# Delta rule in chunks: block inverse merged by 32x32 products between projections, solved rows turned back, output gating moved behind the forming of the next head

### What does this kernel compute?

```python
def short_conv(x, w):                       # 4 taps, causal
    xp = jnp.pad(x, ((0, 0), (K - 1, 0), (0, 0)))
    y = xp[:, 0:T, :] * w[:, 0]
    for i in range(1, K):
        y = y + xp[:, i:i + T, :] * w[:, i]
    return jax.nn.silu(y)

def per_head(qh, kh, vh, gh, bh):           # S is 128 x 32
    def step(S, inp):
        qt, kt, vt, gt, bt = inp
        S = S * jnp.exp(gt)
        delta = (vt - kt @ S) * bt
        S = S + kt[:, None] * delta[None, :]
        return (S, qt @ S)

q = l2norm(short_conv(hidden_states @ Wq, conv_wq))
k = l2norm(short_conv(hidden_states @ Wk, conv_wk))
o = gated_delta_rule(q, k, v, g, beta)
o_n = o * jax.lax.rsqrt(jnp.mean(o * o, axis=-1, keepdims=True) + NORM_EPS) * norm_w
o_n = o_n * jax.nn.silu(gg)
```

### What was edited?

- The merge to 64x64 used 32 full 128x128 products and 16 transposes (of 32-bit numbers). It now uses 80 products of 32x32, and writes its results in the same tiles `L` and `U` in which the blocks arrive, without separate `L32` and `U32`.
- The transfers are regrouped. The blocks that level 2 needs come first, the rest later (`rest_back`), and all of them are now issued behind the sending of the next head's blocks. The transposed copy of the blocks is made by ScalarE (`turn_blocks`) and no longer by GpSimd, and the two sign changes are gone.
- In each chunk the state's products with keys and queries are one set of matmuls with 32 columns of weights, whose result is copied and turned back; so is the solution `eps`, which takes one more copy on ScalarE (`keep_eps`) and one more transpose (`turn_eps`) on the recurrence's path.
- Projections 0 and 1 of a head move from `recur` into `turn`, around level 2; in `recur` the remaining six are placed as halves in the first three chunks.
- On VectorE `gate_out` moves behind the forming, next to `finish`; a convolution (`convolve(q + 1, 0)`) follows ahead of `keep_l`; `scan_decays` moves from the first chunk to the end of the last.

```diff
--- before.py
+++ after.py
...
-        U32, L32, X2 = (kept.wide[:].rearrange("p (n t c) -> p n t c", n=3, t=TILES)[:, n, :, :] for n in range(3))
-        U, L = sb("U", [P, TILES, P]), sb("L", [P, TILES, P])
...
         R = sb("R", [P, BATCH, D_V])
         S, S_decayed = sb("S", [P, BATCH, D_V]), sb("S_decayed", [P, BATCH, D_V])
...
-        o, oqT, fqT = sb("o", [P, TILES, D_V]), sb("oqT", [P, P]), sb("fqT", [P, P])
+        o, oqT, fqT, epsT = sb("o", [P, TILES, D_V]), sb("oqT", [P, P]), sb("fqT", [P, 2 * P]), sb("epsT", [P, P])
...
+            def load_blocks(n):
                 sp.wait_ge(blk_out, 16 * NB * (n + 1))
...
+            def exchange(n, m):
+                sp.wait_ge(subst, STEPS * (n + 1))
+                if n:
+                    sp.wait_ge(rest_back, 48 * n)
+                sp.dma_start(u_blk.rearrange("j c s t -> (j c) (s t)"), blk[:].rearrange("p s t -> p (s t)")).then_inc(u_out, 16)
                 sp.wait_ge(turned_l, n + 1)
...
-                sp.dma_start(u_blk.rearrange("j c s t -> (j c) (s t)"), blk[:].rearrange("p s t -> p (s t)")).then_inc(u_out, 16)
+                if m < D_H:
+                    spread_blocks(m)
+                if n:
+                    sp.wait_ge(solved, CH * n)
+                else:
+                    sp.wait_ge(zeroed, 2)
+
+                def back(tile, blocks, j, done):
+                    sp.dma_start(tile[q4[j], :, q4[j]], blocks[j, :, :, :].rearrange("c s t -> s c t")).then_inc(done, 16)
+
                 sp.wait_ge(l_out, 16 * n + 16)
...
                 sp.sem_inc(sp_carrier)
-                for j in range(NB):
-                    r = slice(BLK * j, BLK * (j + 1))
-                    sp.dma_start(L32[r, :, r], l_blk[j, :, :, :].rearrange("c s t -> s c t")).then_inc(l_back, 16)
+                back(L, l_blk, 0, l_back)
+                back(L, l_blk, 2, l_back)
                 sp.wait_ge(u_out, 16 * n + 16)
-                for j in range(NB):
-                    r = slice(BLK * j, BLK * (j + 1))
-                    sp.dma_start(U32[r, :, r], u_blk[j, :, :, :].rearrange("c s t -> s c t")).then_inc(u_back, 16)
+                back(U, u_blk, 1, u_back)
+                back(U, u_blk, 3, u_back)
+                if m < D_H:
+                    load_blocks(m)
+                back(L, l_blk, 1, rest_back)
+                back(U, u_blk, 2, rest_back)
+                back(U, u_blk, 0, rest_back)
...
+            def turn_eps(n, c):
+                pe.wait_ge(epsT_ready, CH * n + c + 1)
+                nc.tensor.transpose(LB[1][:, 1, :], epsT[:], ident[:]).then_inc(eps_turned, 1)
...
             def level2_x(n, i):
+                b = ORDER[i]
                 if i == 0:
-                    pe.wait_ge(l_back, 16 * NB * (n + 1))
+                    pe.wait_ge(l_back, 32 * (n + 1))
                 pe.wait_ge(k_ready, BATCH * n + i + 1)
-                times(ORDER[i], AT[:, n % 2, :, :], L32).then_inc(x2, 1)
-
-            def level2_l(n, i):
+                for c in range(CH):
+                    for j in (0, 2):
+                        last = nc.tensor.matmul(LB[b][q4[j + 1], c, q4[j]], AT[q4[j], n % 2, b * CH + c, q4[j + 1]], L[q4[j], b * CH + c, q4[j]], start=True, stop=True)
+                last.then_inc(x2, 1)
+
+            def level2_lu(n, i):
+                b = ORDER[i]
                 if i == 0:
-                    pe.wait_ge(u_back, 16 * NB * (n + 1))
+                    pe.wait_ge(u_back, 32 * (n + 1))
                 pe.wait_ge(x2_e, BATCH * n + i + 1)
-                times(ORDER[i], U32, X2).then_inc(l2, 1)
-
-            def level2_u(n):
+                pe.sem_inc(carrier)
+                for c in range(CH):
+                    last = nc.tensor.matmul(LB[b][q4[1], c, q4[0]], U[q4[1], b * CH + c, q4[1]], X2[q4[1], b * CH + c, q4[0]], start=True, stop=True)
+                last.then_inc(l2, 1)
+                for c in range(CH):
+                    for j in (0, 2):
+                        last = nc.tensor.matmul(LB[b][q4[j], c, q4[j + 1]], X2[q4[j + 1], b * CH + c, q4[j]], U[q4[j + 1], b * CH + c, q4[j + 1]], start=True, stop=True)
+                last.then_inc(u2, 1)
+
+            def level3(n):
+                pe.wait_ge(rest_back, 48 * (n + 1))
                 for i, b in enumerate(ORDER):
                     pe.wait_ge(l2_e, BATCH * n + i + 1)
-                    for c in range(CH):
-                        last = nc.tensor.transpose(LB[b][:, c, :], L[:, b * CH + c, :], ident[:])
...
-                for i, b in enumerate(ORDER):
-                    pe.wait_ge(u2_e, BATCH * n + i + 1)
...
             def turn(m, q):
-                if 0 <= m < D_H:
-                    turn_keys(m, ORDER[:3])
+                invert, form, ahead = 0 <= m < D_H, q < D_H, q + 1 < D_H
+                if invert:
+                    if m == 0:
+                        turn_keys(m, ORDER[:2])
+                    turn_keys(m, ORDER[2:3])
+                if form:
+                    sum_squares(q, 1)
                 if 1 <= m:
                     turn_out(m - 1, CH - 1)
-                if q < D_H:
+                if form:
                     correlate(q, 0)
-                    sum_squares(q, 1)
                     correlate(q, 1)
-                if 0 <= m < D_H:
+                    turn_sums(q, 1)
+                if invert:
                     turn_keys(m, ORDER[3:])
-                if q < D_H:
-                    turn_sums(q, 1)
+                if form:
                     for f in range(2, 8):
                         correlate(q, f)
-                if 0 <= m < D_H:
+                if ahead:
+                    project(q + 1, 0)
+                    project_half(q + 1, 1, 0)
+                if invert:
                     for i in range(BATCH):
                         level2_x(m, i)
+                if ahead:
+                    project_half(q + 1, 1, 1)
+                if invert:
                     for i in range(BATCH):
-                        level2_l(m, i)
-                    level2_u(m)
+                        level2_lu(m, i)
                     level3(m)
             def prepare(n):
-                for f in range(8):
+                for f in range(2 if n else 0, 8):
                     project(n, f)
...
                     if c:
                         pe.wait_ge(s_ready, (CH - 1) * n + c)
-                        for b in range(BATCH):
...
-                        last.then_inc(from_k, 1)
                         if (CH - 1) * n + c > 1:
                             pe.wait_ge(fs_ready, (CH - 1) * n + c - 1)
                         for b in range(BATCH):
-                            last = nc.tensor.matmul(DB[32 * b:32 * b + 32, 0:P], S[:, b, :], kq[:, n % KQ_BUFS, 1, b, c * P:(c + 1) * P], start=True, stop=True)
+                            last = nc.tensor.matmul(DB[32 * b:32 * b + 32, 0:2 * P], S[:, b, :], kq[:, n % KQ_BUFS, :, b, c * P:(c + 1) * P], start=True, stop=True)
                         last.then_inc(from_q, 1)
                         turn_out(n, c - 1)
-                    if ahead:
-                        project(n + 2, 2 * c)
+                    if fill:
+                        project_half(n + 2, 2 * c + 2, 0)
+                    if c == CH - 1 and n + 1 < D_H:
+                        turn_keys(n + 1, ORDER[:1])
                     if c:
                         turn_past(n, c)
+                    if fill:
+                        project_half(n + 2, 2 * c + 2, 1)
+                    if c == CH - 1:
+                        if n + 1 < D_H:
+                            turn_keys(n + 1, ORDER[1:2])
+                        if ahead:
+                            turn_sums(n + 2, 0)
                     pe.wait_ge(r_ready, CH * n + c + 1)
                     for b in range(BATCH):
-                        last = nc.tensor.matmul(LB[1][:, b, 0:D_V], U[:, b * CH + c, :], R[:, b, :], start=True, stop=True)
+                        last = nc.tensor.matmul(LB[1][32 * b:32 * b + 32, 0, :], R[:, b, :], U[:, b * CH + c, :], start=True, stop=True)
                     last.then_inc(solved, 1)
-                    if ahead:
-                        project(n + 2, 2 * c + 1)
+                    if fill:
+                        project_half(n + 2, 2 * c + 3, 0)
+                    turn_eps(n, c)
+                    if fill:
...
+
+            def keep_eps(n, c):
+                act.wait_ge(solved, CH * n + c + 1)
+                if CH * n + c:
+                    act.wait_ge(eps_turned, CH * n + c)
+                nc.scalar.activation(epsT[:], LB[1][:, 0, :], ACT.Copy).then_inc(epsT_ready, 1)
...
-                if n == 0 and i == 0:
-                    act.wait_ge(zeroed, 3)
-                cut(X2[:, rows[b], :], LB[b], q4[1], q4[0], sign=-1.0)
-                cut(X2[:, rows[b], :], LB[b], q4[3], q4[2], x2_e, sign=-1.0)
+                cut(X2[:, rows[b], :], LB[b], q4[1], q4[0])
+                cut(X2[:, rows[b], :], LB[b], q4[3], q4[2], x2_e)
+
```

(130 more changed lines are left out.)

99 lines of the change are left out of this document (43 added, 56 removed).

### What did one profiled run look like?

How to read it: one execution, slowest core, us unless ns; L and a number is a source line. 1 busy time by engine, 2 the same in 40 slices (tenths; PEclk the granted TensorE clock), 3 DMA queues, 4 the chain that set the end, 5 groups by cost and what they waited for, 6 DMA issues and landing times. The chain is left out here.

```text
span 1740.9 us, 27074 instructions
## 1 busy us (share of the span) xinstructions
PE 1467.9 (84%) x10172; PEld 988.4 (57%) x10172; DVE 1061.8 (61%) x2457; ACT 668.3 (38%) x1321; POOL 636.5 (37%) x1037
## 2 busy tenths in 40 slices
PE   6899898899699969675999999999999987696872
PEld 4555554555366645234676657665776576564662
DVE  4666767665344445684777777777777731346543
ACT  3344444433222215542544554555445431122112
POOL 3110101000000000126866786768666871101443
PEclk7899999999899989898999999999999976798996
DMA  2000000000202011412044213432343113511454
GB/s 66 1 1 1 14 25 1 26 1 13 73 13 77 25 49 75 127 43 49 22 82 86 65 36 72 86 65 40 67 85 77 28 25 73 167 49 43 107 121 134
DMA packets 222483, 96.33 MB, mean 55 GB/s; under 512 B 165865, under 2 KB 211090, under 8 KB 222354
## 3 DMA queue, kind: packets, MB, share of 16 engines
q1 hardware_dynamic: 216978, 82.02, 19.8%
q0 software_dynamic: 5376, 12.59, 2.9%
HBM read 62.89 MB, written 31.69 MB: 54 GB/s over the span
## 5 line engine op out<-in xcount | busy, mean ns | idle before, releaser
L1911 DVE SCALAR_TENSOR_TENSOR carried_x<-d_prep,k_cw,carried_x 128x511 f32<-128x511 f32 (+2 forms) x288 | 214.5, 746 | 23.7 <-ACT carried_x L1761 16.7
L1887 POOL TENSOR_TENSOR d_blk<-d_blk,k_small 64x30 f32<-64x30 f32 (+4 forms) x360 | 202.2, 562 | 28.2
L1883 POOL TENSOR_TENSOR k_small<-d_blk 64x30 f32<-64x30 f32 (+4 forms) x360 | 192.1, 534 | 27.3
L1565 PE MATMUL d_prep<-k_hT,k_w 128*128 128x512 f32 x384 | 188.7, 615 | 15.9 <-DVE carried_x L1911 5.2
L605 DVE TENSOR_REDUCE a_top<-a_turn 128x4 f32<-128x512 f32 (+3 forms) x240 | 148.6, 651 | 54.2 <-PE a_turn L243 40.6
L466 ACT ACTIVATE a_probs<-a_acc 128x896 f32<-128x896 f32 x128 | 116.2, 916 | 110.0 <-PE a_acc L282 76.6
L1596 PE MATMUL d_prep<-d_kq 128*128 128x256 f32 x384 | 102.6, 408 | 49.3 <-DVE d_AT L1954 27.1
L528 POOL TENSOR_SCALAR a_stack<-a_parts 128x64 bf16<-128x64 bf16 x128 | 29.2, 262 | 241.8 <-DVE a_parts L590 241.8
L1596 PEld LDWEIGHTS d_prep<-d_kq 128*128 128x128 f32 x384 | 68.9, 196 | 84.3 <-DVE d_AT L1954 39.5
L1761 ACT ACTIVATE carried_x<-d_prep,k_cw 128x512 f32<-128x512 f32 x96 | 66.0, 687 | 125.2 <-PE d_prep L1565 124.9
L1565 PEld LDWEIGHTS d_prep<-k_hT,k_w 128*128 128x128 f32 x384 | 68.1, 197 | 76.8 <-issue 53.1
(11 more groups left out here) (357 smaller groups left out, 3299.0 us busy)
## 6 DMA issues: line engine op xcount, KB each, us to landing
d_alpha<-mid_alpha SPq DMA_DIRECT2D x48, 256.0 KB, 4.2
mid_x<-carried_x POOLq DMA_DIRECT2D x8, 512.0 KB, 3.4
carried_x<-mid_x SPq DMA_DIRECT2D x8, 512.0 KB, 3.9
mid_gate<-p_gate SPq DMA_DIRECT2D x4, 768.0 KB, 3.4
mid_v<-k_wide SPq DMA_DIRECT2D x4, 768.0 KB, 3.6
d_v_h<-mid_v SPq DMA_DIRECT2D x12, 256.0 KB, 6.6
d_gate_h<-mid_gate SPq DMA_DIRECT2D x12, 256.0 KB, 5.3
mid_a_blk<-d_AT SPq DMA_DIRECT2D x48, 64.0 KB, 2.4
```

The costliest lines, as they stand in the source:

```text
L1565: last = nc.tensor.matmul(PB[f % 2][:], w[:, n % 2, i, k, :], hT[:, k, b * T:(b + 1) * T], start=k == 0, stop=k == CK - 1)
L1883: nc.gpsimd.tensor_tensor(pr, blk[:, 0:t, t:t + 1].broadcast_to([lanes, t, m]), blk[:, t:t + 1, t + 1:BLK].broadcast_to([lanes, t, m]), AL ...
L1887: nc.gpsimd.tensor_tensor(blk[:, 0:t, t + 1:BLK], blk[:, 0:t, t + 1:BLK], pr, ALU.subtract).then_inc(subst, 1)
L1911: ins = nc.vector.scalar_tensor_tensor(dst, PB[f % 2][:, 0:T - j], cw[:, n % 2, f % 2, TAPS - 1 - j:TAPS - j], dst, ALU.mult, ALU.add)
```

### How long did it take before?

| | before |
|---|---|
| median of 3 runs | 1738.49 us (1736.69 to 1739.8) |
| the profiled execution | 1742.73 us, of which the span is 1740.9 us |
| PE busy | 1467.9 us (84%), 10172 matmuls |
| VectorE busy | 1061.8 us (61%) |
| ScalarE busy | 668.3 us (38%) |
| GpSimd busy | 636.5 us (37%) |
| mean granted TensorE clock | 0.93 |

### What happened to the run time?

Run time went up by 2.4%.

The changed kernel takes 1782.64 us (median of 4, 1780.84 to 1783.63) against 1739.14 us before, a ratio of 1.0241 with the 95% interval 1.0222 to 1.0261: 43.5 us slower. It was forecast at 1720 us.

The account below looks back on a forecast made before the run. TensorE's order was taken to bound the stage, except where VectorE paces forming and the chunks' convolution. Terms -2.3 - 4 + 2.5 + 2 gave -1.8 us a head, -18 us over ten heads: 1720 us, between 1697 and 1750.

Parts of the forecast that it names:

- smaller products: In level 2 of the merge, small products in halves of 32 columns take 5 us instead of 9.0, saving 4 a head.
- gating off the path: On VectorE between the last chunk and the forming, gating stood for 2.3 us a head, which leaves the path.
- the scan at its new place: At VectorE's end of the last chunk, the 4.8 us scan adds 2.5 us a head; the leaving convolution pays about half.
- a wait for blocks: Blocks return only after the next head's matrices are sent; two projections cover part, leaving 2 us of new wait.
- The move of the projections is even: The last chunk loses its projections, but two come back around level 2; counted as even.
- The named counter-case: VectorE waits for GpSimd's root, then convolves, before copying level 2's results; merge ends 3 us later, kernel 1751 us; slower 0.23.
- The ends of the stage are even: At the ends of the stage, outside the sum per head, no gain or loss was counted.

### Why the forecast of a gain was wrong

The forecast added 1.8 us a head of gain, from smaller products (-4), gating off the path (-2.3), the scan at its new place (+2.5) and a wait for blocks (+2), and named 1720 us. The kernel became 43.5 us slower. **The main cause is the order of two instructions on VectorE: the scan of the decays (4.56 us) was moved to the end of the last chunk ahead of the taking of the norms' sums (0.16 us), and TensorE's next sum of squares waits for these sums.** With these two lines swapped and nothing else the kernel took 1737.9 us, 44.8 us less than the change and no more than the kernel before. With the scan put back into the first chunk alone it took 1733.9 us.

- **"The scan costs 2.5 us, as the convolution that leaves pays for half."** This is the step that failed most. The price was counted on VectorE alone, as one busy time against another, and the wait that it would give TensorE was left out. But on an engine that works in order an instruction also delays all that stands behind it: here a copy of 0.16 us that hands a PSUM bank back to TensorE. TensorE stood still for 3.63 us, VectorE then for 2.52 us for TensorE's answer and 1.49 us for the first products, and the part of a head from its second chunk up to forming (the making of `AT` and `qkT`) grew by 0.9 us, though gating and two projections had left it. With the two lines swapped this part is 4.1 us shorter, with the scan in the first chunk 5.2 us. So the scan as such costs about 1 us at its new place, and its order ahead of the sums 4.1 us, which had no term. Whether the convolution that left paid for half of the scan was not run.
- **No term for the clock.** The kernel before ran a whole head at a granted clock of 1.00, and all prices were taken from there. After the change the granted clock fell to 0.50 in the gap of 3.6 us and stayed there for the 4.4 us behind it. With the gap filled by needless matmuls, VectorE's wait left as it was, the clock stayed at 1.00 and 12.3 us came back. So about 12 of the 44.8 us are clock, after a loss of 0.7 us a head in the merge, and by subtraction some 32 hang on the wait. A second stretch at half clock, 10 to 17 us long, runs from level 3 (the merge to 128x128) into the first chunk: from level 3 to the second chunk a head took 3.8 us more than before. The Trainium skill says it in "TensorE: Matmul & The Clock Gate", section "Loop structure matters more than you think": matmuls behind a long wait run cold. The trace agrees, 1.94 us for a sum of squares behind the gap and 1.07 us elsewhere in the same head.
- **"Level 2 saves 4 us, and the late blocks cost 2."** Both terms were too small, and they nearly cancelled, which was luck. The products were cheaper than assumed: 1.20 us and about 1.5 us, 2.7 us in all against 9.0 us before, 6.3 us saved. The first blocks come 1.94 us late and the rest of them 1.16 us late, 3.1 us in all. The way from the end of forming to level 3 grew from 7.9 to 10.0 us, because two projections now stand in it (2.81 and 1.12 us); without these 3.9 us it is 1.8 us shorter, where the two terms made it 2 us shorter.
- **"The move of the projections is even."** No run shows that. They add 3.9 us to the merge. The last chunk, from the state's product with the queries to the first `qkT`, took 10.7 us before and 7.6 us with the scan back in the first chunk: 3.1 us less, though gating and a convolution of VectorE, about 2.3 us each there before, had left it as well.
- **Where the gain went.** With the sums ahead of the scan the kernel only equals the one before: it wins 3.2 us a head up to forming and 2.2 us in forming, and loses 2.4 us in the merge, 2.3 us in level 3 and its copies and 0.9 us in the first chunk. The last two hold the same products and projections as before, and one more turn of `eps`, but from level 3 on they run at half clock, for 10 to 17 us in eight heads of nine. With the two gaps of the merge filled on top, 23.7 us more came back, to 1714.2 us, 1.5% less than before; in the seven heads of nine that then kept the full clock there, the two parts took 4.2 and 5.6 us, where the kernel before took 4.2 and 6.8 us. The 32x32 products run at full clock in these heads, so with the gaps filled they don't take it down.
- **The named counter-case** was that VectorE, gating and waiting for GpSimd ahead of its copies, holds the merge. It is real but was hidden behind the late blocks: with the blocks ahead of the spread TensorE waited 2.92 us for those copies, and of the 3.1 us a head of removed waits only about 1 us was gained, 8 us in all. It was not what made the kernel slower.
- **Gating off the path, -2.3 us.** This term was too large for what gating held up. TensorE began the first product of forming only at 1036.13 us in the kernel before, after a wait of 1.52 us for ScalarE, not for gating; the first `qkT` came at 1037.83 us. With the scan in the first chunk the first `qkT` follows that product by 1.13 us. So gating held it for some 0.6 us (1.70 - 1.13), an estimate from these two traces. Gating was not run alone.
- **"The ends of the stage are even."** They were not: level 3 of the last head follows that of the one before after 46.1 us instead of 54.9 us, 8.8 us less.

What stays open: whether the merge keeps the full clock with no gap and no filling. With the sums, the blocks and the copies all moved forward (1733.0 us) a gap of 2.38 us remained, for the last three transfers, and the clock fell. Nor is it known why in two of nine heads it fell with the gaps filled, and in six for 3.5 us in the forming. The 8.8 us won in the last head were not taken apart, and no run had the first gap and those of the merge filled together.

### What carries over to other kernels?

When work moves on an in-order engine, don't only add its busy time: list what stands behind it, and who waits for that, above all a short instruction that hands a buffer back. Count a new idle stretch of TensorE as two prices, the stretch and the half-clock work that may follow it, and look in the trace which gaps do that: here 3.6 us did, and gaps of 1.5 and 1.8 us in the kernel before did not. The second price was about a quarter of the loss at the first gap. With that gap gone, the stages at half clock behind the merge still took 3.2 us a head more than before, half of what the smaller products had saved. A wait removed shows the next one behind it (blocks, then copies, then the last blocks), so price a chain of waits by its last link.

### What did the hardware show?

- In a gap of 3.6 us the granted clock fell from 1.00 to 0.50 while TensorE stood still, and the engine was then busy for 4.40 of 4.40 us before it rose again. A gap of 1.94 us kept 1.00; behind it came 32x32 products, half a projection and a second gap of 1.16 us, and 1 us into level 3 the clock fell to 0.50 and stayed there for 10.2 us, in which TensorE was busy for 9.73 us.
- 64 instructions of 32x32, two for each product and the products alternating between two tiles of the array, took 1.20 us, each lasting 191 ns: their starts are on average (1200 - 191) / 63 = 16 ns apart. "TensorE: Matmul & The Clock Gate" of the Trainium skill, section "Wait — 56ns, not 53.3ns?", has about 25 ns as the least distance of two starts; here, over products on two tiles, the measurement decides, 16 ns on average.
- With the first gap filled, the half-clock stretch of the merge was 17 us long in seven heads of nine, in three of nine without the filling (10 to 14 us in the others), so the clock's price in one stage is not that of another.
